# Relative attention: who copies the probabilities, when the queries are spread, and in which order small transfers are issued

## The diff under test

Four parts. In the attention stage, of the 16 probability copies of a unit ScalarE makes four instead of two (the second tile of steps 1, 3, 4 and 5 of the eight). VectorE spreads the queries with two of four heads in each of the steps 0 and 1 (second half) and 5 and 6 (first half), where it spread all four heads in step 0 and in step 4. SyncE issues the wrapped row ahead of the values. In the projection stage GpSimd issues the stores of spare rows on its own queue, with a semaphore that nothing but its own end waits for.

```diff
--- before.py
+++ after.py
@@ -1501,12 +1501,12 @@
     return dve.tensor_tensor(lo, value, hi.bitcast(F32), ALU.subtract)
 
 
-def qkv_phase(nc, x, ident, w, scratch):
+def qkv_phase(nc, x, ident, w, scratch, spare_stored):
 
 
 
     SCALE = float(1.0 / np.sqrt(np.float32(HD)))
-    STORES = 16 * 9
+    STORES = 16 * 7
 
     FREE_BANKS = 2
     with Phase(nc, "qkv") as ph:
@@ -1552,6 +1552,7 @@
         stored = ph.sem("stored")
         stored_qk = [ph.sem(f"stored_qk{i}") for i in range(2)]
         ones_set = ph.sem("ones_set")
+        spare_set = ph.sem("spare_set")
         loads = [(wq[:], w["wq"]), (wk[:], w["wk"]), (wv[:], w["wv"]), (wp[:], w["wp"]), (bq[:], w["bq"]),
                  (bk[:], w["bk"]), (bp[:], w["bp"]), (u[:], w["u"]), (v[:], w["v"]),
                  (bv[:], w["bv"].to_broadcast([P, S])), (embT[:], w["embT"]), (head_mask[:], w["head_mask"])]
@@ -1590,8 +1591,6 @@
                         for slot, part in ((0, 0), (1, 0), (2, 1)):
                             sp.dma_start(parts_out(scratch["k"], b, slot), k_parts[par][:, part, :].bitcast(F32))\
                                 .then_inc(stored_qk[par], 16)
-                        sp.dma_start(spare_rows(scratch["q"], b), ones[:]).then_inc(stored_qk[par], 16)
-                        sp.dma_start(spare_rows(scratch["k"], b), zeros[:]).then_inc(stored_qk[par], 16)
                         sp.dma_start(values_of(scratch, b), values[par][:].rearrange("p g t h c -> p (g t h c)"))\
                             .then_inc(stored_qk[par], 16)
                 sp.wait_ge(stored, 16 * (B + 6))
@@ -1607,11 +1606,15 @@
                 last.then_inc(ones_set, 1)
                 ln.pool_rstd(pool, 0)
                 ln.pool_rstd(pool, 1)
+                pool.wait_ge(spare_set, 1)
 
                 def body(b, par):
                     if has_next(b + 1):
                         ln.pool_rstd(pool, b + 2)
+                    pool.dma_start(spare_rows(scratch["q"], b), ones[:]).then_inc(spare_stored, 16)
+                    pool.dma_start(spare_rows(scratch["k"], b), zeros[:]).then_inc(spare_stored, 16)
                 over_batches(pool, body)
+                pool.wait_ge(spare_stored, 16 * 2 * B)
 
             @block.tensor
             def _(pe):
@@ -1662,7 +1665,7 @@
                 dve.sem_inc(v_done, FREE_BANKS)
                 dve.sem_inc(parts_used, 2)
                 dve.memset(zeros[:], 0.0)
-                dve.memset(ones[:], 1.0)
+                dve.memset(ones[:], 1.0).then_inc(spare_set, 1)
                 dve.wait_ge(loaded, all_loaded)
                 dve.tensor_tensor(sum_u[:], bq[:], u[:], ALU.add)
                 dve.tensor_tensor(v_minus_u[:], v[:], u[:], ALU.subtract).then_inc(sums_done, 1)
@@ -1762,8 +1765,10 @@
     STEPS = HEAD_GROUPS * RUN // 2
     UNIT = RUN // 2
     T_LAG, PV_LAG, BACK_LAG, OUT_LAG = 2, 3, 4, 5
-    ACT_COPIES = (4, 5)
+    ACT_COPIES = (1, 3, 4, 5)
     TURNS = 3
+    SECOND_HALVES = {0: (0, 1), 1: (2, 3)}
+    FIRST_HALVES = {5: (0, 1), 6: (2, 3)}
     AHEAD = [(0, 1), (2,), (3,), (4,), (5, 6), (7,), (), ()]
     PIECES = [(2 * far + near) * EIGHT + 4 * half + i for i in range(4) for near in range(2) for far in range(2)
               for half in range(2)]
@@ -1963,12 +1968,11 @@
                         load_keys(*unit_after(b, g, 1))
                     if unit_after(b, g, 2):
                         move_behind(*unit_after(b, g, 2))
+                        move_wrapped(*unit_after(b, g, 2))
                     if unit_after(b, g, 1):
                         if not first:
                             wait_apart(sp, pv_ready, TILES * N, passed)
                         load_values(*unit_after(b, g, 1))
-                    if unit_after(b, g, 2):
-                        move_wrapped(*unit_after(b, g, 2))
                     if g == 0 and has_previous(b.n):
                         store_outputs(b.moved(-1))
                     if unit_after(b, g, 3):
@@ -2143,21 +2147,23 @@
             def _(dve):
                 dve.memset(o_ps[:], 0.0).then_inc(own_set, 1)
 
-                def spread_queries(b, g, half):
+                def spread_queries(b, g, half, heads):
                     M = b.unit(g)
-                    dve.wait_ge(queries_staged, 16 * (2 * M + half + 1))
-                    if not (b.known() and M < TURNS):
-                        wait_apart(dve, s_ready, RUN * (M - TURNS) + RUN // 2 * (half + 1), passed)
-                    for h in range(GROUP):
+                    if heads[0] == 0:
+                        dve.wait_ge(queries_staged, 16 * (2 * M + half + 1))
+                        if not (b.known() and M < TURNS):
+                            wait_apart(dve, s_ready, RUN * (M - TURNS) + RUN // 2 * (half + 1), passed)
+                    for h in heads:
                         last = dve.tensor_copy(block_of(queries[b.buffer(g)][half], h),
                                                staged[h * SLOT:(h + 1) * SLOT, :].rearrange(
                                                    "k (r a l) -> k r a l", a=GROUP, l=EIGHT))
-                    last.then_inc(queries_spread, 1)
+                    if heads[-1] == GROUP - 1:
+                        last.then_inc(queries_spread, 1)
 
                 for g in range(TURNS):
                     for half in range(2):
                         dve.wait_ge(zeros_set, 2 * g + half + 1)
-                        spread_queries(batch(0), g, half)
+                        spread_queries(batch(0), g, half, range(GROUP))
 
                 def add_shifted(b, s, c):
                     g, r = s // UNIT, 2 * (s % UNIT) + c
@@ -2194,14 +2200,14 @@
                             copy_probs(*lag(b, s, T_LAG), c)
                     if lag(b, s, OUT_LAG) and lag(b, s, OUT_LAG)[1] % UNIT == UNIT - 1:
                         outputs(*lag(b, s, OUT_LAG))
-                    if lag(b, s, 0) and s % UNIT == 0 and not (b.known() and b.n == 0 and s == 0):
+                    if lag(b, s, 0) and s % UNIT in SECOND_HALVES and not (b.known() and b.unit(s // UNIT) == 0):
                         unit = unit_after(b, s // UNIT, 2)
                         if unit:
-                            spread_queries(*unit, 1)
-                    if lag(b, s, 0) and s % UNIT == UNIT // 2:
+                            spread_queries(*unit, 1, SECOND_HALVES[s % UNIT])
+                    if lag(b, s, 0) and s % UNIT in FIRST_HALVES:
                         unit = unit_after(b, s // UNIT, 3)
                         if unit:
-                            spread_queries(*unit, 0)
+                            spread_queries(*unit, 0, FIRST_HALVES[s % UNIT])
                 over_steps(dve, step)
 
 
@@ -2325,6 +2331,7 @@
         returned_a = [ph.sem(f"returned_a{i}") for i in range(3)]
         returned_b = [ph.sem(f"returned_b{i}") for i in range(3)]
         pieces_moved = [ph.sem(f"pieces_moved{i}") for i in range(2)]
+        spare_stored = ph.sem("spare_stored")
         first_loads = [(ident[:], a["ident"]), (iota[:], a["iota"].to_broadcast([P, EXPERTS]))]
 
         with Phase(nc, "wp") as wp:
@@ -2337,7 +2344,7 @@
         top1_ffn_phase(nc, "moe0b", x, ident, iota, moe0)
         top2_ffn_phase(nc, "moe1a", x, ident, iota, moe1, scratch, rows_zeroed, scattered_a, returned_a)
         qkv_phase(nc, x, ident, {n: a["r_" + n] for n in ("wq", "wk", "wv", "wp", "bq", "bk", "bp", "u", "v",
-                                                          "bv", "embT", "head_mask")}, scratch)
+                                                          "bv", "embT", "head_mask")}, scratch, spare_stored)
         relative_attention_phase(nc, x, ident, scratch, pieces_moved)
         out_projection_phase(nc, x, ident, {"wo": a["r_wo"], "bo": a["r_bo"]}, scratch)
         top2_ffn_phase(nc, "moe1b", x, ident, iota, moe1, scratch, rows_zeroed, scattered_b, returned_b,
```

## The computation

```python
# layer 1 attention, one of six residual steps on x (16 x 512 x 128, 16 heads of 8)
def _relative_shift(x):
    b, h, s, _ = x.shape
    x = jnp.pad(x, ((0, 0), (0, 0), (0, 0), (1, 0)))
    x = x.reshape(b, h, s + 1, s)
    return x[:, :, 1:, :].reshape(b, h, s, s)
...
q = heads(x @ Wq + bq)
k = heads(x @ Wk + bk)
val = heads(x @ Wv + bv)
pos = _sinusoid_pos_emb(S, D) @ Wp + bp
pos = pos.reshape(S, H, P).transpose(1, 0, 2)
content_score = jnp.einsum('bhsp,bhtp->bhst', q + u, k)
pos_score = jnp.einsum('bhsp,htp->bhst', q + v, pos)
pos_score = _relative_shift(pos_score)
score = (content_score + pos_score) / jnp.sqrt(jnp.float32(P))
weights = jax.nn.softmax(score, axis=-1)
out = jnp.einsum('bhst,bhtp->bhsp', weights, val)
...
x = x + 0.5 * _L0_ffn_ref(_layernorm(x, axis=-1), ...)
x = x + _L0_attn_ref(_layernorm(x, axis=-1), ...)
x = x + 0.5 * _L0_ffn_ref(_layernorm(x, axis=-1), ...)
x = x + 0.5 * _L1_ffn_ref(_layernorm(x, axis=-1), ...)
x = x + _L1_attn_ref(_layernorm(x, axis=-1), ...)
x = x + 0.5 * _L1_ffn_ref(_layernorm(x, axis=-1), ...)
```

## The kernel as it stood

| | |
|---|---|
| time, median of 3 runs (lowest, highest) | 3679.59 us (3677.22, 3679.63) |
| profiled execution, time and span | 3680.32 us, 3678.5 us |
| busy over the span | PE 83%, DVE 78%, ACT 61%, POOL 57% |
| attention stage, by the window 1650 to 1850 us | PE 180.74, DVE 175.33, ACT 165.23, POOL 157.44 of 200 us, DMA share 0.87 |
| projection stage, by the window 1340 to 1440 us | PE 59.42, DVE 66.56, ACT 23.48 of 100 us, DMA share 0.97 |

### Profiler output for the unedited kernel

How to read it: one execution, slowest core, us unless ns; L and a number is a source line. 1 busy time by engine, 2 the same in 40 slices (tenths; PEclk the granted TensorE clock), 3 DMA queues, 4 the chain that set the end, 5 groups by cost and what they waited for, 6 DMA issues and landing times. The chain is left out here.

```text
span 3678.5 us, 76903 instructions
## 1 busy us (share of the span) xinstructions
PE 3042.0 (83%) x22900; PEld 2329.6 (63%) x22900; DVE 2874.5 (78%) x8528; ACT 2239.6 (61%) x3242; POOL 2090.8 (57%) x2926
## 2 busy tenths in 40 slices
PE   7996769957999544799889888898898997579994
PEld 6883358856788422466666666666666665468883
DVE  7887978877777654588888888888888886677774
ACT  3443324425677412688878887887888885257772
POOL 2221211137466511778878777777787774674664
PEclk9996679977899876799999999999999999679997
DMA  9202000001277678788888887887888885213776
GB/s 382 102 0 106 0 13 0 0 31 46 90 245 246 218 238 269 185 208 214 212 201 206 205 211 198 206 219 190 210 214 209 208 218 145 96 46 122 246 246 221
DMA packets 487330, 608.71 MB, mean 165 GB/s; under 512 B 269281, under 2 KB 328689, under 8 KB 483506
## 3 DMA queue, kind: packets, MB, share of 16 engines
q0 software_dynamic: 313088, 307.66, 33.2%
q1 hardware_dynamic: 173874, 296.60, 26.1%
HBM read 182.63 MB, written 133.17 MB: 86 GB/s over the span
## 5 line engine op out<-in xcount | busy, mean ns | idle before, releaser
L1995 POOL DMA_DIRECT2D rel_score<-rel_padded x1376 | 846.5, 624 | 249.3 <-DMA rel_padded<-rel_padded 155.9
L2099 ACT COPY rel_padded<-rel_u 128x1024 f32<-128x1024 f32 x512 | 519.4, 1015 | 216.7 <-PE rel_u L2013 191.6
L2025 PE MATMUL rel_s<-rel_keys,rel_queries 128*128 128x512 f32 x1024 | 472.2, 472 | 99.0 <-DVE rel_neg_max L2168 89.7
L2105 ACT ACTIVATE rel_score<-rel_score,rel_neg_max 128x512 f32<-128x512 f32 x688 | 493.8, 724 | 94.8 <-DVE rel_neg_max L2168 69.0
L2168 DVE CUSTOM_DVE_ANT_0 rel_score<-rel_s,rel_score 128x512 f32<-128x512 f32 x688 | 470.1, 684 | 88.1 <-PE rel_s L2025 54.4
L2013 PE MATMUL rel_u<-rel_pos,rel_queries 128*128 128x512 f32 x1024 | 434.8, 448 | 109.9 <-ACT rel_padded L2099 80.5
L2174 DVE COPY rel_score<-rel_tps 128x512 f32<-128x512 f32 x602 | 414.3, 689 | 78.5 <-PE rel_tps L2035 72.0
L1995 POOL DMA_DIRECT2D all_x<-rel_padded x672 | 413.6, 624 | 107.5 <-DMA rel_padded<-rel_padded 70.7
L2035 PE MATMUL rel_tps<-all_ident,rel_score 128*128 128x128 f32 x2752 | 361.1, 274 | 6.8 <-issue 6.3
L2035 PEld LDWEIGHTS rel_tps<-all_ident,rel_score 128*128 128x128 f32 x2752 | 324.7, 142 | 51.9 <-issue 9.5
L2025 PEld LDWEIGHTS rel_s<-rel_keys,rel_queries 128*128 128x128 f32 x1024 | 188.6, 189 | 247.2 <-DVE rel_neg_max L2168 187.1
(11 more groups left out here) (363 smaller groups left out, 6820.2 us busy)
## 6 DMA issues: line engine op xcount, KB each, us to landing
rel_score<-rel_padded POOLq DMA_DIRECT2D x1376, 128.0 KB, 5.8
all_x<-rel_padded POOLq DMA_DIRECT2D x672, 128.0 KB, 5.7
moe1a_w<-w_rows_scratch SPq DMA_DIRECT2D x78, 512.0 KB, 4.7
moe1b_w<-w_rows_scratch SPq DMA_DIRECT2D x78, 512.0 KB
expert_rows_scratch<-moe0a_zeros SPq DMA_DIRECT2D x24, 1397.5 KB, 35.3
rel_staged<-q_scratch SPq DMA_DIRECT2D x128, 128.0 KB, 5.4
rel_keys<-k_scratch SPq DMA_DIRECT2D x64, 256.0 KB, 7.1
rel_padded<-rel_padded SPq DMA_DIRECT2D x64, 224.0 KB, 7.4
```

Of the source, the lines that this page charges most:

```text
L1995: pool.dma_start(run_of(b.buffer(g), piece), shifted_run_of(g % 2, piece))\
L2025: pe.matmul(s_ps[c][:], queries[b.buffer(g)][z // 4][:, row * P:(row + 1) * P], keys[g % 2][:], start=True, stop=True).then_inc(s_ready, 1)
L2099: act.copy(padded[g % 2][:, 2 * z:2 * z + 2, 1:PAD_W], u_ps[:].rearrange("p (r e) -> p r e", r=2)).then_inc(u_copied, 1)
L2105: act.activation(rows, rows, ACT.Exp, bias=neg_max[:, s % 4 * 2 + c:s % 4 * 2 + c + 1], scale=-1.0).then_inc(p_done, 1)
```

## On the chip

Slower: a run takes 1.6% more time than it did.

The changed kernel takes 3736.22 us (median of 4 runs, 3725.94 to 3748.07), the kernel before 3678.40 us (median of 4): a ratio of 1.0161 with a 95% interval of 1.0129 to 1.0192. It is slower by 58 us; the forecast was 3655 us.

A forecast was written before the change was run, and what follows sets the result against it. No engine is full in the attention stage; they wait for each other in a ring. TensorE's shorter wait for VectorE gives 25 us, nothing is counted for spare rows, and later moves stand against it: 3655 us, range 3612 to 3705.

The forecast's parts named there:

- the ring: Attention stage: engines wait for each other; ahead of the content scores TensorE waits 84.7 us for VectorE, in 61 units.
- the chain of transfers: Attention stage, counted against the gain: spreading ends about 3 us later, delaying the moved rows; part should vanish behind queued transfers.
- TensorE's wait for VectorE, 1.4 us a unit, would shrink by a good quarter: Attention stage, ahead of the content scores: two copies leave VectorE, saving 0.4 us a unit, 25 us over 64 units.
- The spreading no longer falls on single steps: Attention stage: the spreading is no longer concentrated in single steps; named beside the engines' evened loads, with no size given.
- The later moves make the pieces late by 1 us in each unit: Attention stage, strongest way to slower: pieces late by 1 us a unit beyond the gain, about 3710 us; slower had 0.35.
- seldom late: Attention stage: GpSimd's pieces are seldom late, 28.9 us of VectorE's idle time, so part of the delay should vanish.
- Nothing for the spare rows: Projection stage: DMA share was 0.97 already and the bytes stay, so no gain was counted for the spare rows' stores.

## Looking back

### Why the prediction was wrong

The forecast was 3655 us, faster by about 25; the kernel took 3736 us, slower by 58.

The main cause is the new place of the spreading. The spreading in four steps, alone, made the kernel slower by 2.15% (3752 us). It does this in two ways. The larger one is the ring in which TensorE, VectorE and ScalarE wait for each other. Of the eight steps of a unit (each from TensorE's first content product in it to that of the next, medians), TensorE has two rounds of unshifted products in steps 0 and 4, and VectorE has to wait for it. There the four instructions that spread half of the queries (casts, about 1.3 us together) were nearly free: with the first halves alone moved out of step 4, to steps 5 and 6, that step took TensorE 4.31 us in the place of 4.32, and step 5 the same 2.25. Behind steps 1 and 5 VectorE runs without a gap, and two casts there (0.57 us) push its next additions back: TensorE's step 3 grew from 2.26 to 2.74 us and its step 7 from 1.44 to 2.02, and the long steps did not get shorter. With SyncE's queue reordered so that no addition waited for a piece, the spreading still cost 1.46% (3731 us), with units of 25.58 us against 24.60. The smaller way is the chain of transfers: the rows that SyncE moves behind each partition's run left 9.92 us into a unit instead of 6.32 (medians), and pieces came later.

In the changed kernel the copies on ScalarE change where the ring pays. They give VectorE back its time ahead of step 7 (1.45 us again), step 3 keeps its loss (2.76 us, 0.50 more), and step 4 is longer by 0.45 us and step 5 shorter by 0.24, since the second unshifted product of step 4 now waits longer for ScalarE. That wait in TensorE's timeline, before:

```profile
1718.39 0.73 PE L2013 MATMUL rel_u<-rel_pos,rel_queries 128*128 128x512 f32 x2 [0.23 <-ACT rel_padded L2099]
```

and in the changed kernel:

```profile
1725.83 0.73 PE L2017 MATMUL rel_u<-rel_pos,rel_queries 128*128 128x512 f32 x2 [0.77 <-ACT rel_padded L2103]
```

For the changed kernel the sum closes: a unit that waits for no piece took 25.31 us in the place of 24.60, and 0.71 us more in each of 60 full units is 43 us; the units that wait for pieces add 25 times 0.73 us, 18 us, where before it was 20 times 0.44, 9 us; the stage began 2.4 us later. That is 54 of the 56 us between the two profiled spans (3734.7 and 3678.5).

Point by point:
- That TensorE's wait for VectorE, 1.4 us a unit, would shrink by a good quarter and give 25 us: this step failed. With only the two copies moved to ScalarE, VectorE's busy time in 200 us fell from 175.3 to 167.8 us, the kernel kept its time (ratio 1.0009, interval 0.9999 to 1.0018), and TensorE's wait was 54.5 us against 54.6 in the same 1000 us. The step took busy time off an engine for time off the ring: six of TensorE's eight steps did not move, step 4 grew by 0.33 us and step 5 shrank by 0.24. The 1.4 us lie ahead of the second content product of steps 0, 2 and 6 (0.48, 0.23 and 0.72 us in the median), and they are 0.47, 0.22 and 0.72 with the copies moved and in the changed kernel alike.
- "The spreading no longer falls on single steps", counted as a help: this is the step that set the sign. It was never asked in which steps VectorE had time to spare. The profile before gave signs: TensorE's steps 0 and 4, 4.77 and 4.32 us, were the longest of the eight, and one addition behind the four casts of step 0 VectorE still waited for TensorE's transposition:

```profile
1706.99 1.26 DVE L2152 CAST rel_queries<-rel_staged 32x256 fp32r<-32x256 f32 x4
...
1709.61 0.69 DVE L2174 COPY rel_score<-rel_tps 128x512 f32<-128x512 f32 x1 [0.63 <-PE rel_tps L2035]
```

- "The later moves make the pieces late by 1 us in each unit", the way to the other side, with 3710 us: the mechanism is there, and the moves left 3.6 us later (median), near the 3 us that were foreseen, but in the changed kernel it is the lesser part, some 9 us. Its price does not come out of its words: 1 us in each of 64 units on top of 3680 us would be 3744. The sign was thus given 0.35 for a reason that brings only a small part of the loss. The pieces were also nearer to late than the prediction read, "seldom late" by 28.9 us of idle time: of that, 13.4 us is the wait at the start of the stage, but 20 of the later units did wait, and in the median unit the last piece landed only 0.5 us ahead of the addition. That the delay of the moves cost so little in the changed kernel fits its longer units, which give the pieces more time. Where the units stay shorter, it dominates: with only the second halves of the queries spread in two steps (0 and 1), VectorE waited 86.9 us for pieces in the stage instead of 19.7, and the kernel took 3756 us.
- "Nothing for the spare rows": right within a few us. The DMA share in the projections was 0.97 before and is 0.96 after (1350 to 1450 us), and the attention stage's first product starts 2.4 us later, less than the 4.9 us by which it differs between executions with the same projections. The Trainium skill says (Trainium Kernel Development and Optimization, Key Constraints) that issuing from several engines' queues only saves the issue time, since all run on the same 16 DMA engines; this stage, whose DMA share and time stayed with the stores on a second queue, agrees.

The Trainium skill's advice is to improve the most contended engine (Perfetto Trace Analysis, Identifying Performance Opportunities); it finds it by occupancy for VectorE, ScalarE and GpSimd, and judges TensorE by other measures than the busy share of its matmuls, the busy share of its weight loads among them. By occupancy VectorE came first of those three, at 175.3 of 200 us, and TensorE's weight loads were busy for 130.7; but relieving VectorE alone brought nothing, so here the measurement differs. Nor does the occupancy show the loss: VectorE's fell to 159.3 us in the slower kernel.

Left open: the order of wrapped row and values was not run alone, nor were the spare rows. By the traces the order made no row leave earlier: the wrapped row went out 19.7 us into a unit with it and 19.5 without (medians, both with the new spreading). With both and the spreading, but not the copies, the kernel took 3747 us, beside 3752 for the spreading alone, and the intervals of the two ratios overlap. Nor was the kernel before run with its moves issued first, which would tell what its own waits for pieces cost, 9 us by the sum above.

### What to carry to other kernels

Where two engines wait for each other in steps of unequal length, price a moved instruction step by step: put the filler work where the other engine has the long step, and don't spread it evenly without looking. Cutting an engine's busy time without asking which step's wait ends last brought nothing here. And before moving a release later, look at what is queued behind it on an in-order queue: here a load that waits for the spreading held up unrelated transfers, and issuing those first removed every wait for pieces.

### What was not expected of the hardware

Losses from a ring of engines and from a chain of transfers don't add: the first halves split alone cost 28 us and the second halves 80, both together 76. The ring is a limit of its own beside the chain's latency: at 25.02 us a unit the late pieces cost VectorE 86.9 us of waits, at 25.58 us 50.8. A wait for a piece also costs less than its length: units before the change with a wait of 1.14 to 1.24 us were longer by 0.47 to 0.58 us. About 0.66 us of such a wait cost nothing: in the units that wait for no piece, VectorE stands idle in step 0 for 0.69 us (median) anyway, mostly for TensorE's transposition.
